# A graph network of five layers on one core: twelve or thirteen dense chunks, and their work spread over the layer

### What does this kernel compute?

```python
h = relu(layernorm(x));  h = relu(h @ enc_w1.T + enc_b1) @ enc_w2.T + enc_b2
def step(h, w):                                   # five layers
    m = h @ w
    agg = segment_sum(m[src], dst, n_nodes)       # 200000 edges, sorted by dst
    gi = agg @ gru_wih.T + gru_bih;  gh = h @ gru_whh.T + gru_bhh
    r, z = sigmoid(ir + hr), sigmoid(iz + hz);  n = tanh(i_n + r * h_n)
    return (1 - z) * n + z * h
out = x + sigmoid(relu(relu(h) @ dec_w1.T + dec_b1) @ dec_w2.T + dec_b2)
```

### Which lines change?

From layer 1 on thirteen chunks are dense (0 to 12) and 12 are gathered (13 to 24). Layer 0 keeps its gathered chunks: its constants are now `EARLY = 12`. The count matrix of chunk 12 is made in stage 0 in the four groups of the last chunk, 8 sets in each. Layers 1 to 4 have a function of their own, `layers`, on every engine, written out without loops except on POOL. A layer has 93 groups (739 gathers) and 92 steps, and 182 pieces: some run before its first group (in layers 2 to 4 the first six even in the last steps of the preceding layer, another six ahead of the first group; in layer 1 eight), the others evenly over all steps but the last seven, 2 or 3 a step. The first strip takes its pieces in the order in which its portions of the table are reloaded. A chunk's GRU starts two steps after its sum is complete, at least three steps behind the chunk before; the last chunk's starts at the last step's end. The portions are reloaded in another order; in layer 0 three of them in the last strip's round and four behind it. Loops' counters are gone where the loops are. The lists of keys are a thirteenth longer.

```diff
-DENSE_CHUNKS = 12
-PAIRS = DENSE_CHUNKS
+DENSE_CHUNKS = 13
+PAIRS = LAST - DENSE_CHUNKS
+EARLY = 12
+FIRST_PORTIONS = ((0, 2, 3, 4, 5, 6, 1), (0, 1, 2, 4, 5, 3, 6))
+AHEAD, FRONT = (0, 6), (8, 12)
+LIGHT = 7
+G_LAST = 7
+TAIL_SETS = CHUNK_SETS // TAIL_GROUPS
+LAYER_STEPS = GROUPS - DENSE_CHUNKS * STEPS
+LAYER_PIECES = DENSE_CHUNKS * PIECES
...
+    def pieces_to(self, step):
+        kind, end = min(1, self.layer - 1), LAYER_STEPS - LIGHT
+        if step < end:
+            return FRONT[kind] + -(-(LAYER_PIECES - FRONT[kind]) * (step + 1) // end)
+        return LAYER_PIECES + (0 if self.layer == LAYERS - 1 else min(AHEAD[1], step + 1 - end))
+    def spread_gru(self):
+        ready = [(self.strip_end(i) + 2, i) for i in range(DENSE_CHUNKS)]
+        ready += [((d + 1) * STEPS + (2 if d < PAIRS - 1 else 1), DENSE_CHUNKS + d) for d in range(PAIRS)]
+        self.gru_at, at = {}, -3
+        for step, chunk in sorted(ready) + [(LAYER_STEPS, LAST)]:
+            at = self.gru_at[chunk] = max(step, at + 3)
...
 # SP
+            def layers(k):
+                load_old(0, J, 0, k.v - 1)
+                for i, p in k.pieces_at(-1):
+                    load_after(i, p)
+                for step in range(LAYER_STEPS + G_LAST):
+                    if step < LAYER_STEPS:
+                        for i, p in k.pieces_at(step):
+                            load_after(i, p)
+                    if step == 1:
+                        load_old(c0, J, 1, k.v - 1)
+                    states_and_tables(step)
+                    for portion in (0, 1, 2, 4, 5):
+                        if k.pieces_to(step - 2) < (DENSE_CHUNKS - 1) * PIECES + 2 * portion + 2 <= k.pieces_to(step - 1):
+                            next_portion(k, portion)
+                    if step == k.gru_at[DENSE_CHUNKS - 1] + 5:
+                        next_portion(k, 3)
+                next_portion(k, 6)
 # ScalarE
+                def widen(i, p):
+                    if i < DENSE_CHUNKS:
+                        expand(k, i, p)
+                    else:
+                        expand(following, 0, p)
+                    if p == 0 and i > 0:
+                        strip_done(k, i - 1)
...
+                    for i, p in k.pieces_at(step):
+                        widen(i, p)
+                    gru_steps(step)
 # VectorE, building
                 for s in range(TAIL_GROUPS):
+                    for t in range(TAIL_SETS // 2):
+                        one_hots(EARLY, TAIL_SETS * s + t)
                     select_next(k, LAST, s, TAIL_GROUPS)
...
+                    for t in range(TAIL_SETS // 2, TAIL_SETS):
+                        one_hots(EARLY, TAIL_SETS * s + t)
+                low_halves(v + CHUNKS, J, r_ps)
 # PE
+                sum_pieces(k.pieces_at(-1))
+                sum_group(k, c0 - 1, STEPS - 1)
+                for step in range(LAYER_STEPS):
+                    c, s = c0 + step // STEPS, step % STEPS
+                    sum_group(k, c, s)
+                    if step == 0:
+                        place_group(k, c0 - 1, STEPS - 1)
+                    if step == LAYER_STEPS - 1:
+                        place_group(k, c, s)
+                    gru_steps(step)
+                    sum_pieces(k.pieces_at(step))
+                    if step < LAYER_STEPS - 1:
+                        place_group(k, c, s)
+                for step in range(LAYER_STEPS, LAYER_STEPS + G_LAST):
+                    gru_steps(step)
```

More of the change, by code:

```diff
@@ L456, in choose @@
                 building(Stage(0))
-                for number in range(1, LAYERS + 1):
-                    strips(Stage(number))
+                strips(Stage(1))
+                for number in range(2, LAYERS + 1):
+                    layers(Stage(number))
         @block.sync
@@ L694, in general @@
                     one_chunk(layer, LAST, LAST_J)
-            choose(sp, general, building, strips)
+            choose(sp, general, building, strips, layers)
             sp.wait_ge(out_stored, 16 * CHUNKS)
@@ L800, in _ @@
             pool.wait_ge(loaded, 16 * N_LOADS)
-            choose(pool, general, building, strips)
+            choose(pool, general, building, strips, layers)
         @block.scalar
@@ new lines, in strip_done, with chunk_step @@
+            def strip_done(k, i):
+                act.wait_ge(unit_used, (i + k.strips + 1) * STRIP_UNITS)
+                nc.scalar.activation(strip_sum[:, :], strip_ps[:, :], ACT.Copy).then_inc(strip_out, 1)
+            def chunk_step(layer, t, v, n, j):
+                last_layer = layer == LAYERS - 1
+                if t == 1:
+                    gates(v, j)
+                if t == 2:
+                    candidate(v, j)
+                if t == 3 and last_layer:
+                    relu_state(v, n, j)
+                if t == 4:
+                    (relu_first(n, j) if last_layer else make_table(v, j))
+                if t == 6 and last_layer:
+                    sigmoid_out(n, j)
@@ L1032, in general @@
                     one_chunk(layer, LAST, LAST_J)
-            choose(act, general, building, strips)
+            choose(act, general, building, strips, layers)
         @block.vector
@@ L1550, in general @@
                     one_chunk(layer, LAST, LAST_J)
-            choose(dve, general, building, strips)
+            choose(dve, general, building, strips, layers)
         @block.tensor
@@ new lines, in sum_piece @@
+            def sum_piece(k, i, p):
+                at_first = isinstance(i, int) and i == 0
+                for u, (a, e) in enumerate(UNITS):
+                    if at_first and p % 2 == 0 and u == 0:
+                        pe.wait_ge(parts_loaded[k.piece(i, p) // 2], 16 * (k.layer + 1))
+                    if k.first_strips and at_first and p == 0 and u == 0:
+                        pe.wait_ge(counts_out, DENSE_CHUNKS * CHUNK_PAIRS)
+                    if p == 0 and u == 0:
+                        wait(pe, strip_out, i + k.strips)
+                    pe.wait_ge(expanded, k.unit(i, p, u) + 1)
+                    for at in range(a, e):
+                        block = k.piece(i, p) * PIECE + at
+                        for half in range(2):
+                            last = mm(strip_ps, parts[:, block, half, :], counts[:, p % 2, at, :],
+                                      start=(p == 0 and at == 0 and half == 0), stop=(p == PIECES - 1 and at == PIECE - 1 and half == 1))
+                    last.then_inc(unit_used, 1)
@@ L1883, in general @@
                     one_chunk(layer, LAST, LAST_J)
-            choose(pe, general, building, strips)
+            choose(pe, general, building, strips, layers)
 BUILD_ROOM = (PORTIONS - 2) * PORTION * 2 * H
```

732 lines of the change are left out of this document (346 added, 386 removed).

### What does the profiler show before the change?

One profiled execution on the slowest core, in us unless ns is written; L12 is line 12 of the kernel. 1 busy time (PEld: TensorE's weight loads), 2 busy tenths in 40 slices (PEclk: granted clock), 3 DMA queues, 4 the chain that ended last, 5 costly groups with the idle time before them and its releaser, 6 DMA issues.

```text
span 5932.3 us, 80340 instructions
## 1 busy us (share of the span) xinstructions
PE 4764.3 (80%) x20751; PEld 3486.9 (59%) x20751; DVE 2526.4 (43%) x7258; ACT 3496.3 (59%) x3014; POOL 4297.3 (72%) x4449
## 2 busy tenths in 40 slices
PE   5566666668887888887788888779888887888898
PEld 3233333356665666665566666556666655666675
DVE  7689888833332333333233333323333332333333
ACT  3466666646555666664566566456666645666665
POOL 2677777767757777776777777677777767777776
PEclk9788887879998999998899999889999988999999
DMA  5655555567786677678676667767667776666665
GB/s 187 220 189 187 187 197 184 185 206 210 211 256 187 206 211 212 202 213 259 186 208 209 210 204 212 249 190 210 209 207 211 211 251 192 196 203 201 203 204 162
DMA packets 812853, 1221.67 MB, mean 206 GB/s; under 512 B 91553, under 2 KB 630562, under 8 KB 806530
## 3 DMA queue, kind: packets, MB, share of 16 engines
q1 hardware_dynamic: 599744, 637.66, 35.0%
q0 software_dynamic: 212496, 580.28, 32.0%
q10 hardware_dynamic: 434, 1.81, 0.1%
HBM read 1039.55 MB, written 179.83 MB: 206 GB/s over the span
## 4 chain that ended last, share of the span: by engine, by line
POOL 66%; issue 22%; PE 5%; DMA 2%; DVE 2%; ACT 1%; POOLq 1%; DVEq 0%; SPq 0%; ACTq 0%
POOL messages L746 66%; DMA messages<-table,src_stage 2%; PE four_ps L1755 1%; PE agg_ps L1626 1%; PE four_ps L1571 1%; DVE gate_r L1102 0%; PE r_ps L1642 0%; POOLq L137 0%; PE r_ps L1579 0%; DMA raw<-adjacency 0%; PE z_ps L1642 0%; PE r_ps L1646 0%; PE agg_ps L1633 0%; DVE room L1063 0%; PE r_ps L1653 0%
## 5 line engine op out<-in xcount | busy, mean ns | idle before, releaser
L746 POOL DMA_INDIRECT messages<-table,src_stage x4407 | 4265.5, 968 | 1548.7 <-issue 1367.8
L937 ACT ACTIVATE counts<-raw 128x2048 fp32r<-128x2048 uint8 x1512 | 2448.7, 1687 | 522.3 <-PE four_ps L1755 333.9
L1755 PE MATMUL four_ps<-counts,parts 128*128 128x512 f32 x10584 | 2662.8, 409 | 41.1 <-ACT counts L937 40.9
L1755 PEld LDWEIGHTS four_ps<-counts,parts 128*128 128x128 f32 x10584 | 2040.6, 195 | 568.8 <-issue 154.4
L1201 DVE TENSOR_TENSOR selection<-agg_ps,dst_stage 128x1024 fp32r<-128x1024 bf16 (+1 forms) x554 | 674.4, 1217 | 2372.4 <-PE agg_ps L1633 2370.7
L1626 PE MATMUL agg_ps<-messages,selection 128*128 128x256 f32 x4407 | 771.4, 324 | 715.5 <-DMA messages<-table,src_stage 642.2
L1626 PEld LDWEIGHTS agg_ps<-messages,selection 128*128 128x128 f32 x4407 | 652.6, 216 | 827.6 <-issue 353.0
L899 ACT ACTIVATE room<-four_ps 128x784 uint8<-128x784 f32 x768 | 588.8, 821 | 336.7 <-PE four_ps L1697 332.0
L1697 PE MATMUL four_ps<-room 128*128 128x392 bf16 x1536 | 425.1, 390 | 275.1 <-DVE room L1336 137.9
L1335 DVE TENSOR_SCALAR room<-room 128x392 bf16<-128x392 f16 x1536 | 509.9, 332 | 64.0 <-PE four_ps L1697 50.3
L1225 DVE TENSOR_REDUCE rows<-agg_ps 128x128 f32<-128x256 f32 x554 | 232.5, 420 | 581.1 <-PE agg_ps L1626 580.2
(11 more groups left out here) (175 smaller groups left out, 2710.2 us busy)
## 6 DMA issues: line engine op xcount, KB each, us to landing
raw<-adjacency SPq DMA_DIRECT2D x756, 448.0 KB
adjacency<-room SPq DMA_DIRECT2D x48, 1568.0 KB, 6.0
messages<-table,src_stage POOLq DMA_INDIRECT x4407
parts<-table SPq DMA_DIRECT2D x35, 1792.0 KB, 12.0
table<-table_stage SPq DMA_DIRECT2D x108, 512.0 KB, 3.0
h_old<-states SPq DMA_DIRECT2D x120, 256.0 KB, 4.9
states<-h_new SPq DMA_DIRECT2D x108, 256.0 KB, 3.2
table<-room SPq DMA_DIRECT2D x12, 512.0 KB, 3.0
```

Of the source, the lines that this page charges most:

```text
L746: nc.gpsimd.indirect_dma_start(messages[:, slot, t, :, :].rearrange("p i f -> p (i f)").bitcast(F32), None, table[k.layer % 2], bass.Indir ...
L937: nc.scalar.activation(to, of, ACT.Copy).then_inc(expanded, 1)
L1755: last = mm(strip_ps, parts[:, block, half, :], counts[:, p % 2, a + at, :], start=(block == 0 and half == 0), stop=(block == BLOCKS - 1 a ...
```

### What were the times without the change?

| | us |
|---|---|
| median of 3 runs | 5936.55 (5933.39 to 5939.18) |
| the profiled execution, its own time | 5934.05 |
| its span, from first to last instruction | 5932.3 |
| POOL busy in the span | 4297.3 (72%) |
| PE busy | 4764.3 (80%) |
| ACT busy | 3496.3 (59%) |
| DVE busy | 2526.4 (43%) |
| mean granted clock of PE, share of full speed | 0.917 |

### What was expected?

POOL's gathers were taken to bound layers 1 to 4, PE next. Terms -323 + 3 - 32 + 40 + 4 = -308 us gave 5626 against the profiled 5934.05, 5629 us as median; 8-in-10 range 5590 to 5715.

### What happened to the run time?

Run time went down by 5.1%.

The changed kernel takes 5631.6 us (median; 5629.0 to 5638.1) beside 5937.6 us for the kernel before: a ratio of 0.949, interval 0.948 to 0.950. The forecast was 5629. In the profiled execution the span went from 5932.3 to 5630.6 us, 301.7 us less.

A forecast was written before the change was run, and what follows sets the result against it.

The forecast's parts named there:

- What bounds it: Layers 1 to 4: POOL's gathers set the pace, 933 us a layer, with PE next at 877 us.
- Gathers: Layers 1 to 4: 64 gathers fewer a layer, 256 in all, at 1.262 us each: -323 us.
- Ends: Three restarts between layers and the program's end: last gates start earlier, -8 us each, -32 us in all.
- the last group meets an idle PE: Layer's end: chunk 23's GRU is three steps ahead, so the last sum follows a 4.0 us landing; last gates 8 us earlier.
- The gaps of 17 to 20 us: Between layers 1 to 4, a sign in the trace after: POOL's gaps are 17 to 20 us.
- Counts: End of layer 0's building: the thirteenth chunk's counts take 70 us, +40 us on the path, bounds 28 and 55.
- Preamble, layer 0, transfers: Before the first gather +4 us (0 to 14); layer 0's end zero; table reloads in a layer's last strip zero (0 to 18).
- PE as the bound: Rival, layers 1 to 4: at 10.5 us a step PE falls behind POOL; 5660 to 5760, say 5685 us; chance 0.17.
- Ends without gain: Rival, layer ends: portion 3's load and reloads collide with last gathers and stores; 5680 us; chance 0.08.
- its collision of a load with the last gathers: Layer ends: portion 3's load and the reloads collide with the last gathers and stores, so the ends gain nothing; 5680 us.
- The circle of raw bytes and copies: Rival, layers 1 to 4: raw bytes, expansion, matmul and freeing a two-piece ring make 12.8 us steps; some 6450 us; chance 0.04.
- 3 of layer 1's TensorE: Layer 1 with its longer front of pieces: a late PE costs +3 us, bounds 0 and 13.

The follow-up runs named there:

- The changed kernel's other execution: The changed kernel run once more, unaltered, beside the kernel before: 5645.1 us beside 5948.2, ratio 0.949.
- the kernel with the four-call fill: Fastest kernel: changed kernel with counts over 97 building steps, no piece ahead, four unused matmul calls in TensorE's wait before the last sum of layers 1 to 3: 5588.7 us, 0.940.

### Why was the prediction right, step by step?

**What bounds it.** Right: POOL without a break, 739 gathers a layer, and PE waiting for messages. PE was put at 877 us a layer in a POOL time of 933, slack 56; measured 863 to 873 busy in 929 to 932. The kernel with two more matmuls shows that slack directly in layer 2 and its end in layer 1, and twelve chunks in the new order show that the gain is the gathers.

**Gathers.** -323 predicted, -330.9 measured. 256 gathers at the old mean of 1.262 us are the 323; the other 8 us are the pitch of this execution (1.258 in layers 1 and 2). The changed kernel's other execution had 1.261 to 1.265, 3726.7 us for the four layers, which is 322.0 less than before. So the 8 us are variation, not a gain.

**Ends.** The ends did get shorter, but by half of what was forecast: -16.5 in place of -32 (-14.2 for the three restarts; -17.3 in the changed kernel's other execution). A restart falls into three parts. Last gather to last sum was 8.1 to 9.4 us, was put at 4.0, and is 6.8 to 7.8. This is the term that failed: "the last group meets an idle PE". The spread pieces leave PE behind, and the last sum starts right behind a piece and a placing, without a wait for messages. Where that lag is gone the sum still starts only 6.0 to 6.7 us after the last gather, beside the table's load (above); the 4.02 us of the earlier trace rows belong to the layer's second group, at 199 GB/s, while the same chain has 6.33 us near the end of layer 1, at 347 (2765 to 2775). And 2787.47 of the earlier trace rows is the sum of the last group but one, with eight tiles; the last group has three:

```profile
2767.59 6.33 DMA messages<-table,src_stage
...
2789.93 0.92 PE L1626 MATMUL agg_ps<-messages,selection 128*128 128x256 f32 x3
```

Last sum to last gates was 8.1, was put at about 4.2, and is 4.75 to 5.3. Gates to next gather was 10.7 to 12.4, was put at 10.5, and is 10.3 to 11.9, the longer ones at the lower clock. The gaps of 17 to 20 us that the prediction named are those of the kernel with the four-call fill.

**Counts.** +40 predicted, +44.3 measured; all of it on the path, as said. ScalarE at the end of the tail, to be held against the earlier trace rows (start, length):

```profile
1279.28 1.54 ACT L981 ACTIVATE room<-four_ps 128x784 uint8<-128x784 f32 x2 [0.37 <-PE four_ps L1776]
1281.19 1.54 ACT L981 ACTIVATE room<-four_ps 128x784 uint8<-128x784 f32 x2 [0.37 <-PE four_ps L1776]
```

Counting ends at 1282.7 and the next gather comes at 1285.0. From 1205.7, where the counting of twelve chunks ended, that is 77 us where 70 had been taken, between the lower end (59, at 1.83 us a set; now 1.91) and the upper (84).

**Preamble, layer 0, transfers.** +1 for +4, 0.5 for 0, and no gather inside the four layers with more than 0.32 us of idle time before it: the reloads of table parts did not reach POOL. They did reach the rate that the prediction had feared for them: slices of 10 us with these reloads moved up to 355 GB/s, at a DMA share of 1.07 (2700 to 2710), though the 40 us from 2650 to 2690 as a whole only 310. The Trainium skill, "SBUF — State Buffer", section "A bandwidth-pool intuition that's wrong (but worth ruling out)", gives about 358 GB/s between HBM and one core; these slices agree.

**The rivals.** PE as the bound (0.17) did not come about, but was not far: layer 2 took 58 us more of busy time without a gather that waited for it, and layer 1 did not take that much. Ends without gain (0.08) came half true in size; its collision of a load with the last gathers is not in the changed kernel, where the load comes 7.0 to 7.6 us after them, but stands in the kernels without the lag. The circle of raw bytes and copies (0.04) has a step of at most 8.94 us, with six tiles a group. That the time came out within 3 us of the forecast owes something to chance: 8 us of pitch, 3 of layer 1's TensorE and 3 of preamble on one side stand against 16 of ends and 4 of counts on the other.

### What carries over to other kernels?

Count the instructions of the queue that never pauses, take its pitch from the trace, and ask of every other engine only whether its work still fits beside it; adding unused work to that engine measures its slack. Work that is moved off the path must be given a place under cover too: the counts at the building's end cost 44 us, and almost nothing once spread over the building. At a serial restart price each hand-over from the end of a stage, not from a quiet start, and ask how far behind each engine arrives there and which transfer will then stand beside it.

### What did the hardware show that was not expected?

At these restarts a wait of TensorE costs twice: once itself, once through the clock behind it. In the restart behind layer 1 in which PE had waited 4.84 us for messages, the granted clock from the last gather to the last gates was 0.72, its table took 1.91 us and a gate pair 1.06; with 3.60 us of unused matmuls in the wait at layer 2's end the clock was 1.00, the table 1.05 and the pair 0.60, the two levels being 1.2 and 2.4 GHz:

```profile
2740.40:2750.80 10.40, 5.04 (x20) 3.97 (x20) 5.26 (x12) 0.72 (x1) 0.95 (x1) 0.72 0.68 226
```

```profile
3657.70:3666.60 8.90, 6.85 (x28) 3.90 (x27) 5.25 (x12) 0.72 (x1) 0.91 (x1) 1.00 0.76 254
```

(columns as in the earlier trace rows; the first is the kernel with no piece ahead, the second the fastest). At all three ends the clock over this stretch was 0.69 to 0.79 in the first kernel and 0.98 to 1.00 in the second. The Trainium skill, "TensorE: Matmul & The Clock Gate", section "What's actually happening", says that the throttled state is the default and activity releases it; these rows agree. At the first of the three ends of the fastest kernel the fill held the higher level only up to the last gates, whose pairs then took 1.06 us again, and that restart gained nothing.

The pitch of one and the same sequence of gathers moved between 1.258 and 1.263 us from execution to execution: layers 1 to 4 took from 3717.7 to 3730.2 us in the traces in which no gather waited, 12.5 us in a time of 5630, most of what the ends gave.
